# Head scores as 64-row matmuls on one half of the TensorE array, in a two-layer attention and experts kernel

**Profiler page.** One profiled execution on the slowest core, in us unless ns is written; L12 is line 12 of the kernel. 1 busy time (PEld: TensorE's weight loads), 2 busy tenths in 40 slices (PEclk: granted clock), 3 DMA queues, 4 the chain that ended last, 5 costly groups with the idle time before them and its releaser, 6 DMA issues.

```text
span 1529.5 us, 24767 instructions
## 1 busy us (share of the span) xinstructions
PE 1221.3 (80%) x8370; PEld 612.5 (40%) x8370; DVE 1005.2 (66%) x2361; ACT 790.5 (52%) x916; POOL 189.4 (12%) x239
## 2 busy tenths in 40 slices
PE   1795689888787897878977887878978789878877
PEld 1333234433443434524444344434335244454544
DVE  1675878786487847786567865877467875754522
ACT  1274275546454683647545574546736476453252
POOL 8103001210030100210012100301002010110000
PEclk8599799989998999989999899989999899978688
DMA  2000000000000000000000000000000000000000
GB/s 67 8 1 8 0 1 1 9 0 1 9 1 8 1 1 9 8 1 1 1 9 8 1 1 9 8 1 1 1 9 1 1 1 1 8 1 1 7 1 7
DMA packets 12652, 8.19 MB, mean 5 GB/s; under 512 B 1129, under 2 KB 12526, under 8 KB 12526
## 3 DMA queue, kind: packets, MB, share of 16 engines
q1 hardware_dynamic: 12526, 6.50, 1.5%
HBM read 4.40 MB, written 2.10 MB: 4 GB/s over the span
## 4 chain that ended last, share of the span: by engine, by line
PE 41%; DVE 23%; issue 19%; ACT 8%; DVEq 6%; POOL 3%; POOLq 0%; DMA 0%; ACTq 0%
DVE neg_max L846 10%; PE score L1076 9%; PE pv L1118 7%; PE wide L1157 7%; DVEq L745 6%; PE wide L1103 5%; PE score L1169 4%; ACT probs L697 3%; PE turn L984 2%; ACT k_t L681 2%; PE wide L1060 1%; DVE x L947 1%; PE score L1079 1%; ACT room L719 1%; DVE bn L760 1%
## 5 line engine op out<-in xcount | busy, mean ns | idle before, releaser
L846 DVE TENSOR_REDUCE neg_max<-score 128x1 f32<-128x512 f32 (+3 forms) x1024 | 562.6, 586 | 239.4 <-PE score L1079 162.8
L697 ACT ACTIVATE probs<-wide 128x1024 f32<-128x1024 f32 (+3 forms) x512 | 430.9, 863 | 372.2 <-PE wide L1103 197.1
L1076 PE MATMUL score<-k_t,q_t 128*128 128x512 bf16 (+3 forms) x1024 | 369.1, 377 | 173.6 <-DVE neg_max L846 119.7
L1076 PEld LDWEIGHTS score<-k_t,q_t 128*128 128x128 bf16 x1024 | 100.8, 100 | 502.0 <-DVE neg_max L846 348.6
L1103 PE MATMUL wide<-q_t,k_t 128*128 128x512 bf16 (+3 forms) x1024 | 283.4, 349 | 15.4 <-ACT probs L697 6.4
L1118 PE MATMUL pv<-probs,v_one 128*32 128x512 f32 (+3 forms) x2048 | 241.8, 545 | 1.0 <-ACT probs L697 0.8
L1103 PEld LDWEIGHTS wide<-q_t,k_t 128*128 128x128 bf16 x1024 | 97.0, 100 | 97.4 <-ACT probs L697 29.1
L687 ACT ACTIVATE q_t<-turn 128x1024 bf16<-128x1024 bf16 x64 | 65.4, 1022 | 95.7 <-PE turn L1090 95.6
L1079 PE MATMUL score<-mask_qk,id_b 128*128 128x128 bf16 x512 | 113.1, 226 | 0.0
L1106 PE MATMUL wide<-mask_kq,id_b 128*128 128x128 bf16 x512 | 105.1, 226 | 0.0
L1157 PE MATMUL wide<-att_t,wt 128*128 128x512 f32 x144 | 76.0, 669 | 12.0 <-ACT k_t L681 6.8
(11 more groups left out here) (156 smaller groups left out, 1408.5 us busy)
## 6 DMA issues: line engine op xcount, KB each, us to landing
x<-in_L_attn_z_dram SPq DMA_DIRECT2D x8, 256.0 KB, 2.9
out_dram<-x SPq DMA_DIRECT2D x8, 256.0 KB, 2.3
room<-in_L_ffn_e_l_dram SPq DMA_DIRECT2D x2, 256.0 KB
room<-in_L_ffn_e_up_dram SPq DMA_DIRECT2D x2, 128.0 KB
room<-in_L_ffn_e_w_dram SPq DMA_DIRECT2D x2, 128.0 KB
room<-in_L_ffn_e_l_dram SPq DMA_DIRECT2D x2, 128.0 KB
room<-in_L_ffn_e_down_dram SPq DMA_DIRECT2D x2, 128.0 KB
room<-in_L_attn_w_qkv_dram SPq DMA_DIRECT2D x1, 192.0 KB
```

What stands on the lines that cost most here:

```text
L697: nc.scalar.activation(probs[:, i % RING, 2 * half:2 * half + 2, c0:], wide[buf][:, :, c0:], ACT.Exp).then_inc(wide_free[buf], 1)
L846: nc.vector.tensor_reduce(neg_max[:, layer, qb, h:h + 1], score[buf][:, 0:width], AX.X, ALU.max, negate=True).then_inc(score_free, 1)
L1076: ins = nc.tensor.matmul(score[buf][:, 0:width], q_t[layer][:, h // 2, P * qb:P * (qb + 1)], k_t[layer][:, h % 2, h // 2, 0:width], start= ...
```

**Timings so far.**

| what | us |
|---|---|
| time, median of 3 (1520.47 to 1533.33) | 1521.81 |
| the profiled execution's span | 1529.5 |
| PE busy, 8370 matmuls | 1221.3 (80%) |
| PEld (weight loads) busy | 612.5 (40%) |
| DVE busy | 1005.2 (66%) |
| ACT busy | 790.5 (52%) |
| POOL busy | 189.4 (12%) |
| chain of waits | PE 41%, DVE 23%, issue 19%, ACT 8%, DVEq 6%, POOL 3% |

**Task.**

```python
def _L0_attn_ref(z, ln_scale, ln_bias, w_qkv, w_proj, b_proj):   # 16 heads of 8 channels
    zn = layernorm(z) * ln_scale + ln_bias
    q, k, v = split_heads(zn @ w_qkv)
    att = softmax(q @ k.T / sqrt(8))                             # every query sees every key
    return z + merge_heads(att @ v) @ w_proj + b_proj

def _L0_ffn_ref(x, ...):
    h = rms(x, n1_w)
    q, k = rms(heads(h @ wq.T), qn_w), rms(heads(h @ wk.T), kn_w)
    v = heads(h @ wv.T)
    att = softmax(where(causal, q @ k.T / sqrt(8), -inf))        # causal
    ao = merge_heads(att @ v) @ wo.T;  ao[:, :, :32] = 0
    x = x + ao
    xf = rms(x, n2_w)
    wts = top-2 of 4 of softmax(xf @ gate_w.T), renormalized
    moe = sum(wts[:, e] * expert_e(xf) for e in range(4));  moe[:, :, :32] = 0
    return x + moe

x = x + _L0_attn_ref(layernorm(x), ...)
x = x + _L0_ffn_ref(layernorm(x), ...)
```

**Change tried.**

`k_t` becomes one tensor of pairs with both heads' keys, copied from PSUM by ScalarE alone over all 128 partitions; VectorE's copy and GpSimd's zero fill go. Each score matmul contracts over its head's 64 partitions and is placed on that half of the array's rows. The score tiles of a pair of heads alternate between the two heads. The causal mask, before one matmul with the 128x128 identity, becomes two matmuls with a 64-row identity each, over 128 and 64 columns.

```diff
@@ -361,6 +361,7 @@
         cols = sb("cols", [P, 4])
         id_f = sb("id_f", [P, P])
         id_b = sb("id_b", [P, P], BF16)
+        id_half = sb("id_half", [P, 2, P], BF16)
         mask_qk = sb("mask_qk", [P, P], BF16)
         mask_kq = sb("mask_kq", [P, P], BF16)
         before = sb("before", [P, EXPERTS, EXPERTS])
@@ -396,7 +397,7 @@
         k_tok = sb("k_tok", [P, BLOCKS, HEADS, ROWS], BF16)
 
         q_t = [sb(f"q_t{i}", [P, PAIRS, TOKENS], BF16) for i in range(2)]
-        k_t = [sb(f"k_t{i}", [P, 2, PAIRS, TOKENS], BF16) for i in range(2)]
+        k_t = [sb(f"k_t{i}", [P, PAIRS, TOKENS], BF16) for i in range(2)]
         v_one = [sb(f"v_one{i}", [P, BLOCKS, HEADS, 32]) for i in range(2)]
         neg_max = sb("neg_max", [P, 2, BLOCKS, HEADS])
         probs = sb("probs", [P, RING, GROUP, TOKENS])
@@ -474,6 +474,11 @@
         def step_of(now, layer, i):
 
             return now.fill("pv", ("values", layer, i))
+
+        def head_of(tile):
+
+            pair, at = divmod(tile, 2 * BLOCKS)
+            return 2 * pair + at % 2, at // 2
 
         def flat(a):
             return a.rearrange("p a n -> p (a n)")
@@ -540,7 +545,7 @@
                 pool.wait_ge(pool_step, steps[0])
 
             nc.gpsimd.memset(id_f[:, :], 0.0)
-            nc.gpsimd.memset(mask_f[:, :, :], 0.0)
+            nc.gpsimd.memset(tri_f[:, :, :, :], 0.0)
             nc.gpsimd.memset(before[:, :, :], 1.0)
             for i, value in enumerate((LN_EPS, RMS_EPS, -0.5)):
                 nc.gpsimd.memset(eps[:, i, :], value)
@@ -549,21 +554,29 @@
             nc.gpsimd.affine_select(out=id_f[:, :], in_=id_f[:, :], compare_op=ALU.not_equal, fill=1.0,
                                     base=0, pattern=[[-1, P]], channel_multiplier=1)
 
-            nc.gpsimd.affine_select(out=mask_f[:, 0, :], in_=mask_f[:, 0, :], compare_op=ALU.is_ge, fill=MASKED,
-                                    base=0, pattern=[[-1, P]], channel_multiplier=1)
-            nc.gpsimd.affine_select(out=mask_f[:, 1, :], in_=mask_f[:, 1, :], compare_op=ALU.is_ge, fill=MASKED,
-                                    base=0, pattern=[[1, P]], channel_multiplier=-1)
-
+            for a, sign in enumerate((-1, 1)):
+                for half in range(2):
+                    nc.gpsimd.affine_select(out=tri_f[:, a, half, :], in_=tri_f[:, a, half, :], compare_op=ALU.is_ge, fill=MASKED,
+                                            base=sign * ROWS * half, pattern=[[sign, ROWS]], channel_multiplier=-sign)
             nc.gpsimd.affine_select(out=before[:, :, :], in_=before[:, :, :], compare_op=ALU.is_gt, fill=0.0,
                                     base=0, pattern=[[1, EXPERTS], [-1, EXPERTS]], channel_multiplier=0)
             link(nc.gpsimd.affine_select(out=behind[:, :, :], in_=behind[:, :, :], compare_op=ALU.is_gt, fill=0.0,
                                          base=0, pattern=[[-1, EXPERTS], [1, EXPERTS]], channel_multiplier=0))
-            nc.gpsimd.tensor_copy(id_b[:, :], id_f[:, :])
-            nc.gpsimd.tensor_copy(mask_qk[:, :], mask_f[:, 0, :])
-            nc.gpsimd.tensor_copy(mask_kq[:, :], mask_f[:, 1, :]).then_inc(consts, 1)
+
+            nc.gpsimd.affine_select(out=tri_f[:, 0, 1, :], in_=tri_f[:, 0, 1, :], compare_op=ALU.is_ge, fill=0.0,
+                                    base=-ROWS, pattern=[[0, ROWS]], channel_multiplier=1)
+            nc.gpsimd.affine_select(out=tri_f[:, 1, 0, :], in_=tri_f[:, 1, 0, :], compare_op=ALU.is_ge, fill=0.0,
+                                    base=ROWS - 1, pattern=[[0, ROWS]], channel_multiplier=-1)
+            nc.gpsimd.memset(id_half[:, :, :], 0.0)
+            nc.gpsimd.memset(mask_qk[:, ROWS:], MASKED)
+            nc.gpsimd.memset(mask_kq[:, 0:ROWS], MASKED)
+            link(nc.gpsimd.tensor_copy(id_b[:, :], id_f[:, :]))
+            for half in range(2):
+                nc.gpsimd.tensor_tensor(id_half[:, half, ROWS * half:ROWS * (half + 1)], id_f[:, 0:ROWS], id_f[:, ROWS:], ALU.add)
+            nc.gpsimd.tensor_tensor(mask_qk[:, 0:ROWS], tri_f[:, 0, 0, :], tri_f[:, 0, 1, :], ALU.add)
+            nc.gpsimd.tensor_tensor(mask_kq[:, ROWS:], tri_f[:, 1, 0, :], tri_f[:, 1, 1, :], ALU.add).then_inc(consts, 1)
             for i in range(2):
                 nc.gpsimd.memset(q_tok[i][:, :, :, :], 0.0)
-                nc.gpsimd.memset(k_t[i][:, :, :, :], 0.0)
                 nc.gpsimd.memset(v_one[i][:, :, :, :], 0.0)
             link(nc.gpsimd.memset(k_tok[:, :, :, :], 0.0))
             for i in range(2):
@@ -678,8 +691,8 @@
                     if what == "k":
                         buf, full, _, _ = wide_of(now)
                         act.wait_ge(wide_full, full)
-                        nc.scalar.activation(flat(k_t[layer][0:ROWS, 0, 4 * half:4 * half + 4, :]),
-                                             flat(wide[buf][0:ROWS, :, :]).bitcast(BF16), ACT.Copy).then_inc(k_even[layer], 1)
+                        nc.scalar.activation(flat(k_t[layer][:, 4 * half:4 * half + 4, :]),
+                                             flat(wide[buf][:, :, :]).bitcast(BF16), ACT.Copy).then_inc(wide_free[buf], 1)
                 elif name == "max_rows":
 
                     layer, g = args
@@ -828,18 +841,15 @@
                 elif name == "rows":
 
                     layer, what, half = args
-                    buf, full, _, _ = wide_of(now)
-                    dve.wait_ge(wide_full, full)
                     if what == "q":
-                        ins = nc.vector.tensor_copy(flat(q_t[layer][:, 4 * half:4 * half + 4, :]), flat(wide[buf][:, :, :]).bitcast(BF16))
-                    else:
-                        ins = nc.vector.tensor_copy(flat(k_t[layer][ROWS:, 1, 4 * half:4 * half + 4, :]),
-                                                    flat(wide[buf][ROWS:, :, :]).bitcast(BF16))
-                    ins.then_inc(wide_free[buf], 1)
+                        buf, full, _, _ = wide_of(now)
+                        dve.wait_ge(wide_full, full)
+                        nc.vector.tensor_copy(flat(q_t[layer][:, 4 * half:4 * half + 4, :]),
+                                              flat(wide[buf][:, :, :]).bitcast(BF16)).then_inc(wide_free[buf], 1)
                 elif name == "score":
 
                     layer, tile = args
-                    h, qb = divmod(tile, BLOCKS)
+                    h, qb = head_of(tile)
                     width = P * (qb + 1) if layer else TOKENS
                     buf, full, free = score_of(now)
                     dve.wait_ge(score_full, full)
@@ -990,8 +1000,6 @@
                 pe.wait_ge(turn_free, now.count(first + 1, per))
 
 
-            shared = {}
-
             def written(now, *tasks, fill=False):
 
 
@@ -1005,8 +1013,6 @@
                     counts[buf] = max(counts.get(buf, (0, 0)), (first // 2, per // 2))
                 for b, (c, per) in counts.items():
                     pe.wait_ge(wide_free[b], now.count(c, per))
-                if fill and buf in shared:
-                    pe.wait_ge(*shared.pop(buf))
                 return buf
 
             def wide_wait(now):
@@ -1060,23 +1066,25 @@
                             ins = nc.tensor.transpose(dst[:, TOKENS * a + P * k:TOKENS * a + P * (k + 1)],
                                                       src[:, k, 2 * pair:2 * pair + 2, :].rearrange("p h r -> p (h r)"), id_b[:, :])
                     ins.then_inc(wide_full, 1)
-                    if what == "k":
-                        shared[buf] = (k_even[layer], now.seq(2, half + 1))
                 elif name == "score":
 
                     layer, tile = args
-                    h, qb = divmod(tile, BLOCKS)
+                    h, qb = head_of(tile)
                     width = P * (qb + 1) if layer else TOKENS
                     if tile == 0:
 
                         written(now, ("rows", layer, "k", 1), ("rows", layer, "q", 1))
-                        pe.wait_ge(k_even[layer], now.seq(2, 2))
                     buf, _, free = score_of(now)
                     pe.wait_ge(score_free, free)
-                    ins = nc.tensor.matmul(score[buf][:, 0:width], q_t[layer][:, h // 2, P * qb:P * (qb + 1)],
-                                           k_t[layer][:, h % 2, h // 2, 0:width], start=True, stop=not layer)
+                    at = slice(ROWS * (h % 2), ROWS * (h % 2 + 1))
+                    where = (ROWS * (h % 2), 0)
+                    ins = nc.tensor.matmul(score[buf][:, 0:width], q_t[layer][at, h // 2, P * qb:P * (qb + 1)],
+                                           k_t[layer][at, h // 2, 0:width], start=True, stop=not layer, tile_position=where)
                     if layer:
-                        ins = nc.tensor.matmul(score[buf][:, P * qb:width], id_b[:, :], mask_qk[:, :], start=False, stop=True)
+                        nc.tensor.matmul(score[buf][:, P * qb:width], id_half[at, 0, :], mask_qk[at, :],
+                                         start=False, stop=False, tile_position=where)
```

(21 more changed lines are left out.)

**Predicted.** It took TensorE and the handshake on the score buffers to bound the kernel. Its terms summed to 46 us gained; halving TensorE's uncertain 25 us left 34 us, so 1488 us, 8 times in 10 between 1435 and 1530 us.

**After the run.** The kernel now needs 3.0% more time.

The kernel became slower: 1572.11 us (median of 4, 1564.23 to 1574.76) against 1521.52 us, a ratio of 1.030 with a 95% interval of 1.026 to 1.033. The profiled execution has a span of 1567.8 us against 1529.5 us. The profiled execution of before is one of its slower ones: its mean granted clock is 0.915, while twenty executions of that kernel, measured beside the experiments, have 0.913 to 0.925, with a median of 0.922. The four of the kernel after have 0.832 to 0.842, median 0.834.

A forecast was written before the change was run, and what follows sets the result against it.

The forecast's parts named there:

- TensorE gains net about 20 us: On TensorE, overlap of shifted-score pairs saves 67 and 20 us; masks cost 25 us and shape changes 40 us.
- 25 us for masks: Score tiles need two mask matmuls for one; 512 of them at 0.05 to 0.15 us cost an estimated 25 us.
- The strongest way to the other side: Halves don't overlap, every switch on the path: 58 and 25 us more, 21 less, about 1584 us; slower by over 1% 0.14.
- That two halves overlap: Shifted scores: two 512-wide matmuls take 0.39 us, not 0.59; 320 full-width pairs give 67 us, 192 narrower about 20 us.
- The shape switches: Scores' own array shape brings 480 new switches at 0.12 us, some 58 us; part falls in existing waits, so 40 us.
- Scores on opposite halves: Two score tiles overlap only when both buffers are free, and the reductions hold them: 5 us gained.
- VectorE's copies: VectorE loses 32 copies, 39 us; a third counts, 12 us gained.
- The start: GpSimd's two 6.9 us fills of the transposed keys go; less new mask building and weight transposes, 9 us gained.

**Why the prediction was wrong.**

The prediction said 1488 us, between 1435 and 1530, and faster; measured were 1572 us against 1522 us.

TensorE computes the scores twice: once as score tiles, which VectorE reduces one by one to row maxima, and once as shifted scores, in pairs of heads, from which ScalarE takes the exponentials. The change put both on 64 rows.

**The main cause is TensorE's granted clock.** Its mean fell from 0.922 to 0.834 (medians of the executions), which is about 521 us at 1.2 GHz in place of 237. A kernel in which half of the heads' score matmuls merely skip their zero rows, with the shape of the array, the order and every count unchanged, fell from 0.921 to 0.887 and took 1556 us in place of 1526. By that price, 0.27 us for each us at 1.2 GHz, the change's 284 us are worth an estimated 78 us (50 to 107), more than the whole measured loss of 50 us. In matmuls by themselves, in rounds of 8 with a 0.79 us wait between, 128 rows kept 2.4 GHz (37.6 us) and 64 rows had a granted clock of 0.54 (57.9 us). The zeros that the kernel before multiplied were doing something: they kept the clock up. What in the hardware ties the granted clock to the rows in use stays open.

The Trainium skill's page "TensorE: Matmul & The Clock Gate", Part 1, says that the clock is granted by how busy the array has been of late. These traces show one thing more: at equal waits it matters how many rows are in use.

**The step that failed** is "TensorE gains net about 20 us", made up of 67 and 20 us of overlap, less 25 us for masks and 40 us for changes of shape. Each term of it was priced at one clock, from rows taken at 2.4 GHz, and the clock itself was no term: it was put at nothing without a word. The strongest way to the other side, 1584 us, named halves that don't overlap and switches that all lie on the path, not this; that it lies near the measured time is luck, since the halves do overlap.

**That two halves overlap** was right: a pair took 0.38 us in place of 0.59 us. With the shifted scores alone on 64 rows the time stayed at 1525 us (ratio 1.000) in spite of about 850 more switches and a slightly lower clock (0.911). At 0.05 us and 0.27 us each those are worth an estimated 42 and 9 us, so overlap less the new masks brought about 51 us, over half of the 87 us that the prediction summed for the overlap.

**The shape switches** were rightly counted (480 forecast, 459 found) and priced too high in their effect. Each costs 0.105 us in matmuls that alternate, close to the 0.12 us taken, but 475 switches added to the kernel before cost it 23 us, where 40 us were forecast for 480. They are the second cause. The Trainium skill's page "TensorEngine Tiling (Array Packing)", Tiling Modes, says that a change of tiling mode drains the engine; the loss of 0.105 us fits that, though the trace does not show what the engine does in it.

**Scores on opposite halves** were given 5 us of overlap, which was the right caution: score tiles go one at a time, as VectorE's reductions free the buffers, and only 102 of 1023 successive pairs overlap in the kernel after. While one is worked on alone, half of the array idles. With only the scores on 64 rows the clock was 0.862 and the kernel took 1637 us; with only the shifted scores it was 0.911. So most of the clock is lost with the scores.

**VectorE's copies** did go: 39 us of them, while its other work grew a little, so that its busy time fell by 32.5 us. **The start** gained 7.2 us against 9 us. Order of tiles, single copy and dropped fills together are worth about 1% (ratio 1.030 for the whole change, 1.040 with the 64-row matmuls alone), about 15 us, and 22 us if the lower clock of the whole change is taken out; the prediction had 21 us for the last two.

The sum of the estimates is 78 us for the clock, 23 for the switches and 14 for the second mask matmul of each score tile (64 columns, 512 times), less 51 for the overlap of the shifted scores and 22 for the rest: 42 us against 50 us measured. The clock's term alone is uncertain by nearly 30 us, so that the sum comes so close is in part luck. But the same prices also account for two kernels from which they were not taken. With the scores alone on 64 rows they give 57 + 47 + 14 = 118 us, and 112 us were measured. From the shifted scores alone to both, they give 61 - 19 + 14 = 56 us, and 55 us were measured.

**What to carry to other kernels.**

Before an operand's zero rows are cut away, look at the granted clock and at the waits between matmuls: where TensorE waits a part of the time, 64 rows at work one half at a time can bring it down to 1.2 GHz, while two halves at work together did not here. Put matmuls on halves of the array where both can run at once, and leave those that are released one at a time on the full array; but price the switches first, for in this kernel even that came out at 1525 us, no faster than before. Count the shape switches that a change brings along the order of the work, and price them in place by adding some to the old kernel. And when matmuls that a diff does not touch become longer, read the clock before anything else.

**What the runs showed of the hardware.**

- Matmuls of 512 bf16 columns in rounds of 8 with a 0.79 us wait between rounds: granted clock 1.00 with 128 rows of which half are zeros in the moving operand, 0.54 with 64 rows, 1.00 with both halves in use. Back to back, 64 rows keep 1.00. Rows of zeros kept the clock up as rows in use.
- 320 matmuls on two halves took 35.5 us, as long as 160 on the full array.
- A switch between the 64-row and the 128-row shape cost 0.105 us in matmuls that alternate; a step into a 65-row matmul cost none (0.22 us from start to start, of which 0.21 us is streaming).
- Time at 1.2 GHz cost less than the half of it that busy matmuls would lose: about 0.27 us for each us when zero rows were left out, and 0.30 us between executions of one and the same kernel. That the rest lies in waits for other engines is likely, and not shown.
